# Macaron block with relative-position attention: row of maxima and queries issued ahead of the bias, score runs joined, second batch projected in pieces

### What is the reference?

```python
def attn(x):                                     # Wq 128x128, Wk and Wv 32x128 (4 groups), 16 heads of 8
    q = heads(x @ Wq.T) * (1.0 / 8) ** 0.5       # B, 16, 1024, 8
    k, v = groups(x @ Wk.T), groups(x @ Wv.T)    # each group serves 4 heads
    dist = clip(pos[None, :] - pos[:, None], -127, 127) + 127
    scores = einsum('bhqd,bhkd->bhqk', q, k) + einsum('bhqd,kqd->bhqk', q, E[dist])
    return merge(softmax(scores) @ v) @ Wo.T

def ffn(x):                                      # M = 64 channels, INNER = 16 hidden units each
    s = x @ Win + bin_
    h = relu(s[..., None] * W1 + b1)
    return (einsum('btmh,mh->btm', h, W2) + b2) @ Wout + bout

x = x + 0.5 * ffn(layernorm(x))
x = x + attn(layernorm(x))
return x + 0.5 * ffn(layernorm(x))
```

### What was edited?

The row of maxima is issued before the first half of the next skewed load, and the queries before its second half. Two score runs of equal length whose keys lie a constant step apart become one matmul with a two-level access pattern, and the near tiles of query tile 0 are ordered so that theirs join. The second batch's projections are issued in pieces between the banks of the first slots, and its scaling, shifting and cutting move by a slot. In the first FFN pass TensorE sums 10 hidden units instead of 9, so VectorE makes 2 itself instead of 3. The first normalisation stands right behind its own moments, and the work on the position table moves behind the first residual. GpSimd clears and trims the first bias earlier.

```diff
--- before.py
+++ after.py
@@ -40,14 +40,14 @@
 KS = HD * len(Q_PART)
 KM = KS + 3
 
-PE_UNITS = (9, 10, 3, 9)
+PE_UNITS = (10, 10, 3, 9)
 ACT_UNITS = 4
 OWN_UNITS = tuple(INNER - n - ACT_UNITS for n in PE_UNITS)
-ACT_ORDER = ((0, 9, 1, 2, 10, 3, 4, 11, 5, 6, 12, 7, 8),
+ACT_ORDER = ((0, 10, 1, 2, 11, 3, 4, 12, 5, 6, 13, 7, 8, 9),
              (0, 10, 1, 2, 11, 3, 4, 12, 5, 6, 13, 7, 8, 9),
              (3, 4, 0, 5, 1, 6, 2),
              (0, 9, 1, 2, 10, 3, 4, 11, 5, 6, 12, 7, 8))
-DVE_ORDER = ((13, 9, 14, 10, 11, 15, 12),
+DVE_ORDER = ((14, 10, 11, 15, 12, 13),
              (14, 10, 11, 15, 12, 13),
              (7, 3, 8, 4, 9, 5, 10, 6, 11, 12, 13, 14, 15),
              (13, 9, 14, 10, 11, 15, 12))
@@ -153,7 +153,7 @@
 def near_tiles(qt):
 
     if qt == 0:
-        return (3, 0, 1, 2)
+        return (2, 0, 1, 3)
     if qt == QT - 1:
         return (QT - 2, QT - 1, 4, 5)
     return (qt - 1, qt, qt + 1, qt + 2 if qt + 2 < QT else qt - 2)
@@ -175,6 +175,27 @@
         else:
             out.append([i, kt, 1, v])
     return out
+
+
+def steps_of(runs):
+
+    out, left = [], list(runs)
+    while left:
+        place, kt, count, v = left.pop(0)
+        for other in left:
+            step = other[1] - kt + QT * (other[3] - v)
+            if other[2] == count and step > 0:
+                left.remove(other)
+                out.append(((place, other[0]), kt, v, count, step))
+                break
+        else:
+            out.append(((place,), kt, v, count, 0))
+    return out
+
+
+def two_of(block, step):
+
+    return bass.AP(block.tensor, block.offset, [list(block.ap[0]), [step, 2], list(block.ap[1])])
 
 
 def score_tile(sc, t):
@@ -518,9 +539,9 @@
             for quarter in range(4):
                 store_qe(2, quarter)
 
+            max_rows(0)
             sp.wait_ge(x_new, 4)
             load_skewed(2, 0)
-            max_rows(0)
             for i in range(3):
                 sp.wait_ge(*((q_cut_by_act, i + 1) if i < 2 else (q_rest_by_pool, 2)))
                 store_q(1, i)
@@ -533,20 +554,20 @@
             for v in range(UNITS):
                 if v % 2 == 0 and 4 <= v + 2 < UNITS:
                     load_k((v + 2) // 2, 1)
+                if 1 <= v and v + 4 < UNITS:
+                    load_q(v + 4)
                 if 1 <= v and v + 2 < UNITS:
                     load_skewed(v + 2, 1)
-                if 1 <= v and v + 4 < UNITS:
-                    load_q(v + 4)
                 if v + 3 < UNITS:
                     store_qe(v + 3, 1)
                     store_qe(v + 3, 2)
                 if v % 2 == 1 and v + 3 < UNITS:
                     load_k((v + 3) // 2, 0)
+                if v + 1 < UNITS:
+                    max_rows(v + 1)
                 if v + 3 < UNITS:
                     load_skewed(v + 3, 0)
                     store_qe(v + 3, 3)
-                if v + 1 < UNITS:
-                    max_rows(v + 1)
                 if v + 4 < UNITS:
                     store_qe(v + 4, 0)
 
@@ -583,10 +604,11 @@
                 pool.tensor_tensor(x_biased[b], src, bout_all, ALU.add).then_inc(x_biased_ready, 1)
 
             rstd_of(0)
-            rstd_of(1)
             pool.wait_ge(channels_loaded, 16)
             pool.wait_ge(ident_ready, 1)
             for j in range(max(PE_UNITS)):
+                if j == 3:
+                    rstd_of(1)
                 pool.tensor_scalar(w2_diag[:, j, :], ident[:], w2_c[:, j:j + 1], None, ALU.mult).then_inc(diag_ready, 1)
             pool.wait_ge(bout_loaded, 16)
             pool.tensor_scalar(bout[:], bout[:], 0.5, None, ALU.mult).then_inc(bout_halved, 1)
@@ -659,14 +681,14 @@
 
             for quarter in range(4):
                 keep_last(0, quarter)
-            rstd_of(3)
-            for quarter in range(4):
-                keep_last(1, quarter)
             pool.wait_ge(q_stored, PARTS_STORED)
             clear_rest(0, 0)
             pool.wait_ge(k_stored, PARTS_STORED)
             pool.wait_ge(pads_written, 48)
             clear_rest(0, 1)
+            rstd_of(3)
+            for quarter in range(4):
+                keep_last(1, quarter)
             for quarter in range(4):
                 fix(0, quarter)
             pool.wait_ge(g_ready, 2)
@@ -676,10 +698,10 @@
                 clear_rest(1, half)
             for quarter in range(4):
                 fix(1, quarter)
-            rests_of_parts()
             for quarter in range(4):
                 keep_last(2, quarter)
             max_rests(0)
+            rests_of_parts()
             pool.wait_ge(x_new, 4)
             clear_rest(2, 0)
             for quarter in range(2):
@@ -692,10 +714,13 @@
             for v in range(UNITS):
                 if v + 3 < UNITS:
                     keep_last(v + 3, 1)
+
+                if v == 0:
+                    max_rests(1)
                 if v + 2 < UNITS:
                     for quarter in range(2, 4):
                         fix(v + 2, quarter)
-                if v + 1 < UNITS:
+                if 0 < v and v + 1 < UNITS:
                     max_rests(v + 1)
                 if v + 3 < UNITS:
                     for quarter in range(2, 4):
@@ -832,12 +857,13 @@
                     attention_rows(n - AT_SLOT)
                 if n == -S_LEAD + 1:
                     xn_t_copy(3)
+                if n == -S_LEAD + 2:
+                    scale_q(1)
                 if n == -S_LEAD + 3:
-                    scale_q(1)
+                    shift_k(1)
                 if n == -S_LEAD + 4:
-                    shift_k(1)
                     cut(0)
-                if n == -2:
+                if n == -1:
                     cut(1)
                 if n == S_SLOT + 1:
                     s_copy(2)
@@ -975,8 +1001,14 @@
                                     ).then_inc(v_ready, 1)
 
             x1_of = [x1[:, QT * b:QT * b + QT, :] for b in range(B)]
-            moments(0, x_in[0])
-            moments(1, x_in[1])
+            layer_norm(0, x_in[0])
+            layer_norm(1, x_in[1])
+            xn_t_copy(1)
+            dve.wait_ge(channels_loaded, 16)
+            hidden_sum(0)
+            g_total(0)
+            residual(0, x1_of[0])
+            layer_norm(2, x1_of[0])
             dve.wait_ge(e_loaded, 48)
             dve.tensor_copy(e_rev[:, NE:QEW], e_rev[:, NE - 1:NE]).then_inc(e_step, 1)
             dve.wait_ge(e_step, 1)
@@ -985,6 +1017,7 @@
             dve.tensor_copy(e_part[:, 0, :], e_rel).then_inc(e_step, 1)
             dve.wait_ge(e_step, 3)
             dve.tensor_tensor(e_rest, e_rel, e_part[:, 0, :], ALU.subtract).then_inc(e_step, 1)
+            xn_t_copy(2)
             dve.wait_ge(e_step, 4)
             dve.tensor_copy(e_part[:, 1, :], e_rest).then_inc(e_step, 1)
             dve.wait_ge(e_step, 5)
@@ -995,15 +1028,6 @@
                 dve.wait_ge(e_ready, i)
                 dve.scalar_tensor_tensor(out=e_rows[:], in0=e_part[:, i, :], scalar=e_mask[:, i:i + 1], in1=e_rows[:],
                                          op0=ALU.mult, op1=ALU.add).then_inc(e_ready, 1)
-            normalised(0, x_in[0])
-            normalised(1, x_in[1])
-            xn_t_copy(1)
-            dve.wait_ge(channels_loaded, 16)
-            hidden_sum(0)
-            g_total(0)
-            residual(0, x1_of[0])
-            layer_norm(2, x1_of[0])
-            xn_t_copy(2)
             dve.wait_ge(q_scaled, 2)
             split(q_split, q32, q_rest, q_split_step)
             dve.wait_ge(k_shifted, 2)
@@ -1162,26 +1186,37 @@
                     if t % 4 == 3:
                         last.then_inc(y_in_psum, 1)
 
-            def project_q(b):
+            def project_q(b, some=range(2)):
                 pe.wait_ge(w_sorted_ready, 2)
                 copied(B + b)
-                for c in range(2):
+                for c in some:
                     pe.matmul(ps[:, Q_BANKS[b][c], :], wq, xn_t[b][:, c * BANK:(c + 1) * BANK],
                               start=True, stop=True).then_inc(q_in_psum, 1)
 
-            def project_k(b):
-                for c in range(2):
+            def project_k(b, some=range(2)):
+                for c in some:
                     if K_BANKS[b][c] in Q_BANKS[b]:
                         pe.wait_ge(q_scaled, 2 * b + Q_BANKS[b].index(K_BANKS[b][c]) + 1)
                     pe.matmul(ps[0:2 * G * HD, K_BANKS[b][c], :], wk, xn_t[b][:, c * BANK:(c + 1) * BANK],
                               start=True, stop=True).then_inc(k_in_psum, 1)
 
-            def project_v(b):
+            def project_v(b, some=range(QT)):
                 pe.wait_ge(q_scaled, 2 * b + Q_BANKS[b].index(V_BANK[b]) + 1)
-                for t in range(QT):
+                for t in some:
                     last = pe.matmul(ps[:, V_BANK[b], 32 * t:32 * t + 32], xn_t[b][:, P * t:P * t + P], wv,
                                      start=True, stop=True)
-                last.then_inc(v_in_psum, 1)
+                if QT - 1 in some:
+                    last.then_inc(v_in_psum, 1)
+
```

(26 more changed lines are left out.)

### What does the profiler show before the change?

The page is one execution under the profiler, slowest core; times in us unless marked ns, Lnnn a source line. Parts: engine busy times, 40 slices in busy tenths (PEclk is TensorE's granted clock), DMA queues, the critical chain, the costliest instruction groups (busy, mean ns, idle before and its releaser), DMA issues.

```text
span 535.7 us, 13239 instructions
## 1 busy us (share of the span) xinstructions
PE 464.6 (87%) x4878; PEld 244.0 (46%) x4878; DVE 436.7 (82%) x1126; ACT 389.4 (73%) x730; POOL 209.5 (39%) x435
## 2 busy tenths in 40 slices
PE   0788538899999998999899999999989999999566
PEld 0333213345554554545455454555545555443433
DVE  5776646898898988989899898989988899866574
ACT  0584332467898988989899998989988777888034
POOL 6810056865523644343445435244543430210030
PEclk9999555758999999999999999999999999999768
DMA  4004899799968877796879789688885620000011
GB/s 124 1 0 143 227 322 343 257 304 283 319 203 267 256 247 224 236 295 214 275 239 286 223 241 322 198 270 260 256 233 196 201 78 3 5 2 1 0 39 40
DMA packets 82282, 102.19 MB, mean 191 GB/s; under 512 B 4890, under 2 KB 78330, under 8 KB 82218
## 3 DMA queue, kind: packets, MB, share of 16 engines
q1 hardware_dynamic: 81426, 100.86, 60.5%
q10 hardware_dynamic: 792, 0.50, 0.4%
HBM read 61.52 MB, written 39.44 MB: 188 GB/s over the span
## 4 chain that ended last, share of the span: by engine, by line
PE 52%; DVE 20%; DMA 18%; issue 4%; ACT 3%; SPq 1%; POOL 1%; DVEq 0%; ACTq 0%
PE ps L1268 15%; DMA q<-max_row 13%; PE ps L1245 9%; PE ps L1254 8%; PE ps L1227 7%; DVE far_max L1033 6%; DMA qe_dram<-qe_stage 4%; DVE score_copy L1030 3%; PE ps L1151 3%; DVE bias L938 2%; PE ps L1211 2%; PE ps L1285 2%; PE ps L1127 2%; DVE bias L923 1%; PE ps L1296 1%
## 5 line engine op out<-in xcount | busy, mean ns | idle before, releaser
L812 ACT ACTIVATE probs<-ps 128x512 f32<-128x512 f32 x512 | 278.7, 614 | 48.9 <-PE ps L1254 48.6
L1227 PE MATMUL ps<-k,q 48*128 48x256 bf16 (+3 forms) x928 | 191.0, 297 | 8.8 <-DVE near_max L1030 8.0
L1030 DVE CUSTOM_DVE_ANT_0 score_copy<-ps,bias 128x512 bf16<-128x512 f32 x256 | 165.9, 684 | 27.8 <-PE ps L1227 18.5
L1033 DVE TENSOR_REDUCE far_max<-ps 128x1 f32<-128x512 f32 x256 | 174.6, 686 | 16.9 <-PE ps L1227 14.1
L1245 PEld LDWEIGHTS ps<-ident,bias 64*128 64x128 f32 x1408 | 125.1, 139 | 118.0 <-ACT probs L812 91.1
L1254 PE MATMUL ps<-q,k 51*128 51x384 bf16 (+3 forms) x896 | 174.2, 288 | 0.0
L1245 PE MATMUL ps<-ident,bias 64*128 64x64 f32 x1408 | 162.0, 233 | 12.0 <-DMA q<-max_row 10.5
L1268 PE MATMUL ps<-probs,v_all 128*32 128x512 f32 x1024 | 138.1, 612 | 1.7 <-ACT probs L812 1.6
L805 ACT COPY qe_stage<-ps 128x512 f32<-128x512 f32 x128 | 73.9, 584 | 44.2 <-PE ps L1211 28.3
L622 POOL TENSOR_SCALAR_AFFINE_SELECT bias<-bias 128x384 f32<-128x384 f32 (+1 forms) x64 | 37.0, 578 | 134.4 <-DMA bias<-qe_dram 134.3
L1227 PEld LDWEIGHTS ps<-k,q 48*128 48x128 bf16 x928 | 73.8, 96 | 23.1 <-DVE near_max L1030 13.1
(11 more groups left out here) (102 smaller groups left out, 365.6 us busy)
## 6 DMA issues: line engine op xcount, KB each, us to landing
bias<-qe_dram SPq DMA_DIRECT2D x64, 768.0 KB, 6.8
qe_dram<-qe_stage SPq DMA_DIRECT2D x64, 512.0 KB, 7.9
q<-q_rows SPq DMA_DIRECT2D x32, 192.0 KB, 7.3
k<-k_rows SPq DMA_DIRECT2D x32, 102.0 KB
bias<-in_x SPq DMA_DIRECT2D x2, 512.0 KB, 5.8
out<-bias SPq DMA_DIRECT2D x4, 256.0 KB, 2.5
q_rows<-bias SPq DMA_DIRECT2D x1, 768.0 KB, 3.6
q_rows<-late_rows SPq DMA_DIRECT2D x1, 768.0 KB, 4.7
```

The source lines that it names most:

```text
L812: act.activation(probs[:, 4 * (n % 2) + t, :], ps[:, from_bank, :], ACT.Exp).then_inc(t_freed, 1)
L1030: dve.tensor_tensor_reduce(score_copy[:, t, :], ps[:, from_bank, :], bias[:, s, h, qt, :], 1.0, -3.0e38, ALU.add, ALU.max, near_max[:, par ...
L1033: dve.tensor_reduce(far_max[:, par, tile:tile + 1], ps[:, from_bank, :], AX_X, ALU.max).then_inc(s_freed, 1)
L1227: yield pe.matmul(ps[:, entry[1], P * place:P * (place + count)], q_set[rows, s, h, P * qt:P * qt + P], k_set[rows, ks, variant, P * kt:P ...
```

### How fast was the old version?

| what | value |
|---|---|
| time, median of 3 runs | 540.33 us (537.08 to 540.33) |
| the profiled execution | 537.84 us, span 535.7 us |
| busy: TensorE, VectorE, ScalarE, GpSimd | 464.6, 436.7, 389.4, 209.5 us |
| chain that ended last: TensorE, VectorE, DMA, ScalarE | 52%, 20%, 18%, 3% |
| score matmuls (L1227) | 928, 297 ns each by the trace |
| TensorE's granted clock | 1.00 from 142 to 400 us, 0.50 from 60 to 90 us |

### What happened to the run time?

The kernel now needs 4.0% more time.

The kernel after takes 562.54 us (median of 4 runs, 560.31 to 564.85) against 540.33 us: a ratio of 1.0405, 95% interval 1.0316 to 1.0493. The forecast was 516 us.

A forecast was written before the change was run, and what follows sets the result against it. The prediction took the middle to be bound by one wait per unit, TensorE's for the row of maxima, over a nearly full pipeline. It summed 540 - 15 - 5 - 4 - 1 = 515 us and predicted 516 us, range 506 to 528 us.

The forecast's parts named there:

- The wait that should go, 15 us: Middle units: the row of maxima, issued earlier, lands in time; TensorE's wait goes, 1.0 to 1.3 us in about 13 units.
- The other way: Middle units: later bias loads and stores miss their unit, VectorE waits over 1 us more; about 548 us, slower 0.02.
- Joined runs, 5 us: Score matmuls, 704 for 928: half of TensorE's saving counted, 0.4 us per unit, 5 us in all.
- The opening, 5 us: Start: first normalisation from about 9.5 us for 14.13, 4 us; projections in pieces and GpSimd's order, perhaps 1 us.

### Why was the prediction wrong: GpSimd's order turned two earlier issues into a longer wait?

**The main cause.** The change moved two issues in SyncE's queue: the row of maxima ahead of the first half of the next skewed bias load, and the queries ahead of the second half. These two moves alone, made in the kernel before, took it from 541.63 to 556.92 us, a loss of 15.3 us where the whole change lost 22.2 us. They make the second half of the bias reach GpSimd too late, and GpSimd's program cuts the next row of maxima only behind the trims of that half. TensorE then stands still for up to 3.9 us in every second unit, and its clock falls to half. With GpSimd's cut placed ahead of the trims, and all else as in the change, the kernel took 530.39 us, 2% less than the 542.47 us of the kernel before (ratio 0.9806, 0.9739 to 0.9873).

**The wait that should go, 15 us: right about the wait, blind to the next one.** The step said that an earlier row lands in time and frees 1.0 to 1.3 us in each of 13 units. The wait for the row's transfer did go (10.5 us in the waits before, none after), and with GpSimd's cut placed first a unit takes 22.5 us, where the prediction worked out 22.43 us. Twelve units of the middle then take 277.3 us for 284.3 us, with a loss of some 5.5 us at their start (below) in them, so I estimate the term at about 12.5 us. How soon the earlier row lands (2 to 3 us by the prediction) is not shown. The step that failed is the unsaid one, that the path to the row had room at its other end, in GpSimd's cut of the maxima; the delay of the loads behind the row was put at nothing for it. In the trace before, GpSimd had ended the trims of the second half and idled for 0.56 us when the maxima came, in a unit where the keys are loaded just ahead of that half; in other such units it idled for 0.5 to 2.8 us. The waits before showed GpSimd waiting for VectorE's maxima in 15 of 16 units, but not how short some of these waits were.

The timeline shows where the room went in that unit. Counted from the end of one unit's maxima, the trims of the next started 18.96 us later before (174.75 less 155.79 us) and 21.50 us later after (182.66 less 161.16 us), 2.54 us more. With the row moved alone they started 20.45 us later, so some 1.5 us of this come with the row: SyncE's queue waits for the maxima ahead of the bias load. The rest comes with the two issues of queries, which stand in front of the second half for 2.2 us (170.37 to 172.56 us). At the same time the next maxima came after 23.11 us instead of 23.74 us, since the row's own wait was gone. So 0.56 us of idle time became a delay of 2.6 us (2.54 + 0.63 - 0.56), and in later units one of up to 4.1 us.

**Why the two moves cost far more together than alone.** With the row moved alone the kernel took 545.94 us against 542.47 us (one run), with the whole change but the row's move 544.28 us; the two moves together cost 15.3 us. With the row moved alone, the late second half makes two things late: GpSimd's cut, and the queries, whose issues then stand behind that half. In the first two units of the middle with this, every second one, TensorE waited 1.63 and 1.77 us for the queries, and when they came the cut, 2.0 us late, was all but done. It kept its full clock; such a unit took 24.5 us and the next 22.5 us, 47.0 us together, as before. Moving the queries ahead takes their wait away, but it makes the second half later still. With both moves in the kernel before, the cut was 3.6 us late, TensorE waited 3.45 us for it, and the granted clock stood at 0.50 over the 4 us behind the wait; such a unit took 26.0 us and the next, which has no wait of this kind, 25.0 us. Against two units of 22.5 us that is 6.0 us more: 3.5 us in the unit with the wait, and 2.5 us in the one that starts at the slow clock. So the row's gain pays for a delay of 2.0 us, and not for the longer one with the slow clock behind it.

**The other way, named but mispriced.** The prediction's sentence for a slower outcome had bias loads that miss their unit and VectorE waiting, at 548 us and a chance of 0.02. The late load was right. It was VectorE that did not wait: its wait for trimmed bias is 8.8 us before, 8.1 us after, and 7.6 us with the cut placed first. The price, 8 us of loss where 22.2 us were measured, was left at the stall alone, without the clock behind it.

**Joined runs, 5 us: no gain.** 704 matmuls for 928 left the time at 541.48 us for 541.63 us, and TensorE's busy time in score matmuls at 188.2 us against 191.0 us: one matmul takes 338 ns on average where it took 297 ns. A slot stays at 2.72 us, and a unit without a wait takes 22.53 us with joined runs and 22.51 us without. The prediction counted half of what TensorE saves, and so assumed that TensorE's own work sets the slot at least in part. The rows point to the ring of banks instead, in which TensorE waits for ScalarE and ScalarE for TensorE in turn (94.4 us of weight loads waiting on ScalarE); that it is this ring was not tried by itself.

**The opening, 5 us: earned and lost again.** The first normalisation did start at 9.33 us for 14.13 us, and the first residual at 31.90 us for 34.88 us. But TensorE then had a gap (busy 0.27 of 2 us from 28 to 30 us), its clock fell to 0.50, and the 14 matmuls of the second hidden sum took 8.57 us for 6.43 us, so the first query projection came at 43.05 us for 43.43 us. Behind that the change's order in the start of the attention loses some 5.5 us once: the last part of the second batch's queries is stored at 124.78 us for 119.79 us, the first `qe` stores stand behind it in SyncE's queue, ScalarE waits 5.3 us for one, TensorE has no work from 134 to 137 us, its clock falls to 0.50 behind that, and the second unit takes 29.2 us for 23.7 us. All runs with the change's opening had this (28.9 to 29.7 us), none with the opening of before. In the trace GpSimd starts that query work at 110.22 us for 100.80 us, since it stands behind the first cut of maxima; which of the moved lines is to blame was not tried.

**The sum.** In the profiled executions the middle's loss of 23.4 us is this 5.5 us and some 18 us of stalls; the end lost 2.1 us, with the last hidden sum taking 10.9 us for 9.7 us at a lower clock (0.73 for 0.83).

### What carries over to other kernels?

When an issue is moved ahead in an in-order queue, follow each transfer that it passes to the instruction that takes it up, and ask what stands behind that instruction in its engine's program: here the loser was not the late data's user but the next line of GpSimd. A wait at the end of a path hides how little room is left at its start; read the idle time of each engine on the way, unit by unit (0.5 to 2.8 us here), before counting the wait as gain. A TensorE stall is priced with the slow clock that may follow it: here waits of 3.5 to 4.3 us were each followed by a unit that took 2.2 to 2.5 us longer.

### What did the runs show of the hardware that was not expected?

TensorE's granted clock in the 4 us behind a wait did not follow from the length of the wait alone. With the row moved alone, waits of 1.63 and 1.77 us were followed by 1.00 and one of 1.84 us by 0.50; with the queries put back, waits of 1.97 and 2.16 us by 1.00 and one of 1.90 us by 0.50; and in the kernel before a wait of 1.52 us, at 399 us, by 0.57. The longer ones all went one way: five of 2.88 to 3.87 us in the kernel after and five of 3.45 to 4.30 us with the row and the queries moved were followed by 0.50 to 0.52. There the slow clock cost 2.5 us behind a wait that cost 3.5 us (units of 25.0 and 26.0 us for 22.5 us).

Joining score runs, two key runs a step apart in one matmul, left the busy time of the whole group about as it was: 188.2 us for 704 matmuls, 191.0 us for 928.

On VectorE, a plain 128x512 operation took 2.46 us beside a GpSimd addition over 128x1024, where the same one took 0.43 us at other times; this is read from the timeline of the kernel after, at 22.19 and 18.81 us. The maxima step of 128x16, 0.17 us elsewhere, took 0.75 us beside the addition in a GpSimd trim (183.52 us). Neither was tried by itself.
